# Values of both attentions evicted by ScalarE instead of VectorE, with new opening and closing lists and an earlier load of the second x

**Trace summary.** How to read it: one execution, slowest core, us unless ns; L and a number is a source line. 1 busy time by engine, 2 the same in 40 slices (tenths; PEclk the granted TensorE clock), 3 DMA queues, 4 the chain that set the end, 5 groups by cost and what they waited for, 6 DMA issues and landing times. The chain is left out here.

```text
span 1799.8 us, 37444 instructions
## 1 busy us (share of the span) xinstructions
PE 1756.5 (98%) x12163; PEld 1455.0 (81%) x12163; DVE 1381.2 (77%) x4920; ACT 1110.0 (62%) x3292; POOL 1334.4 (74%) x1117
## 2 busy tenths in 40 slices
PE   7999999999999999999999999999999999999887
PEld 5878888888888888888888888888888888877666
DVE  2243888887878788787888878788787778899993
ACT  1355767666666666666666767666566766667542
POOL 0445898877787777778778777878678778787881
PEclk9999999999999999999999999999999999999999
DMA  9012000000000000000000000000000000000000
GB/s 328 11 35 74 2 16 7 16 13 22 4 22 13 24 13 7 27 7 22 13 25 13 7 28 7 22 13 25 10 8 21 16 22 7 7 19 19 7 13 15
DMA packets 39754, 44.18 MB, mean 25 GB/s; under 512 B 4915, under 2 KB 35417, under 8 KB 39305
## 3 DMA queue, kind: packets, MB, share of 16 engines
q1 hardware_dynamic: 35030, 37.54, 7.0%
q10 hardware_dynamic: 4531, 4.25, 0.8%
HBM read 37.48 MB, written 4.29 MB: 23 GB/s over the span
## 5 line engine op out<-in xcount | busy, mean ns | idle before, releaser
L949 POOL TENSOR_SCALAR work<-work 128x512 f32<-128x512 f32 x256 | 391.8, 1531 | 106.3 <-DVE work L1458 89.4
L953 POOL TENSOR_TENSOR work<-work 128x512 f32<-128x512 f32 x256 | 327.4, 1279 | 108.8 <-ACT work L1191 90.9
L1508 PE MATMUL bank<-work,w 128*128 128x256 f32 x1792 | 406.0, 380 | 0.4 <-ACT work L1043 0.4
L1508 PEld LDWEIGHTS bank<-work,w 128*128 128x128 f32 x1792 | 335.7, 191 | 44.8 <-issue 2.2
L1508 PE MATMUL bank<-work 128*32 128x128 f32 (+4 forms) x4308 | 288.6, 342 | 4.0 <-ACT work L1142 0.9
L1191 ACT ACTIVATE work<-bank,nmc 128x256 f32<-128x256 f32 x512 | 217.5, 488 | 85.8 <-DVE work L1451 74.3
L1508 PE MATMUL bank<-work,wm 128*128 128x256 f32 x1072 | 247.2, 381 | 3.2 <-ACT work L1131 2.6
L1443 DVE MAX8 work<-bank 128x8 f32<-128x256 f32 x512 | 192.8, 418 | 70.7 <-PE bank L1508 70.7
L1508 PEld LDWEIGHTS bank<-work 128*32 128x32 f32 (+2 forms) x4308 | 173.3, 131 | 76.7 <-issue 57.9
L1680 PE MATMUL bank<-ident,work 128*128 128x128 f32 x1536 | 219.6, 275 | 12.3 <-DVE work L1492 5.4
L1508 PEld LDWEIGHTS bank<-work,wm 128*128 128x128 f32 x1072 | 199.8, 191 | 30.8 <-issue 3.7
(11 more groups left out here) (168 smaller groups left out, 2848.1 us busy)
## 6 DMA issues: line engine op xcount, KB each, us to landing
bias_row<-gate_rows SPq DMA_DIRECT2D x48, 128.0 KB, 2.9
gate_row<-gate_rows SPq DMA_DIRECT2D x48, 128.0 KB, 3.0
ctx_in<-in_ctx_dram ACTq DMA_DIRECT2D x15, 256.0 KB, 2.7
work<-in_L_xcond_e_w_dram SPq DMA_DIRECT2D x6, 512.0 KB, 6.3
w<-in_L_xcond_e_w_dram SPq DMA_DIRECT2D x6, 512.0 KB, 9.2
wm<-in_L_xcond_w_m_dram SPq DMA_DIRECT2D x6, 512.0 KB, 5.8
work<-in_L_xcond_w_ada_dram SPq DMA_DIRECT2D x1, 2304.0 KB, 10.4
res<-in_x_dram SPq DMA_DIRECT2D x16, 128.0 KB, 2.1
```

The lines of the kernel that those rows point to most:

```text
L949: g.tensor_scalar(s2[:, k % 2, :], s2[:, k % 2, :], 0.5 * REPLACED, None, ALU.is_le).then_inc(mask_ready.sem, 1)
L953: g.tensor_tensor(e, e, s2[:, k % 2, :], ALU.mult).then_inc(p2_ready.sem, 1)
L1508: return nc.tensor.matmul(out_, lhsT, rhs, start=(k == 0), stop=(k == n - 1))
```

**Old kernel.**

| what | value |
|---|---|
| time, median of 3 (lowest to highest) | 1805.02 us (1804.81 to 1806.63) |
| time of the profiled execution | 1802.46 us |
| its span | 1799.8 us |
| PE busy | 1756.5 us (98%) |
| DVE busy | 1381.2 us (77%) |
| ACT busy | 1110.0 us (62%) |
| POOL busy | 1334.4 us (74%) |
| mean granted clock of TensorE | 0.998 of full speed |

**Reference program.**

```python
# block 0: each sequence with its own context (256 rows) and condition vector
nx = layer_norm(x, gamma, beta)
scores = (nx @ Wq) @ (ctx @ Wk).T * 256 ** -0.5
evidence = softmax(scores) @ (ctx @ Wv)
combined = concat([nx, evidence, cond])
probs = softmax(combined @ router_W + router_b)              # 3 experts, all computed
h = silu(combined @ e_w1[e] + e_b1[e])                       # 512 hidden each
routed = sum_e probs[e] * (h[e] @ e_w2[e] + e_b2[e])
g = sigmoid(silu(combined @ gate_w1 + gate_b1) @ gate_w2 + gate_b2)
x = x + g * (routed @ out_w + out_b)
# block 1: shifts, scales and gates m come from the condition vector
h = ln(x) * (1 + sc_msa) + sh_msa
q, k, v = split(roll(h @ w_qkv + b_qkv, -64))                # windows of 128, 16 heads of 16
x = x + g_msa * (roll(softmax(q @ k.T / 4) @ v, 64) @ w_so + b_so)
h = ln(x) * (1 + sc_mca) + sh_mca
q = h @ w_q + b_q;  k, v = split(ctx @ w_kv + b_kv)
top = top_k(q @ k.T / 4, 16)                                 # softmax over the 16 largest
x = x + g_mca * (softmax(top) @ v[top] @ w_co + b_co)
h = ln(x) * (1 + sc_mlp) + sh_mlp
x = x + g_mlp * (silu(h @ w_m1[:, :1024] + b) * (h @ w_m1[:, 1024:] + b) @ w_m2 + b_m2)
```

**Change tried.** The eviction of `v1` and `v2` moves from VectorE's program to ScalarE's: the same two instructions for each, now ScalarE activations of the kind Copy, with the same waits and signals. In the steady turn they stand behind `q1` and behind `e1_0` of ScalarE's list. The load of the second x stands right behind the first, ahead of the weight `Wv`, instead of behind the experts' second weights. All opening and closing lists are reordered; shown are the first lines of TensorE's opening, and parts of the two closings that hold the moved items. No other computation changes.

```diff
--- before.py
+++ after.py
@@ -52,8 +52,8 @@
     "R2_2@-1",
     "t2_12@-1 hT1@1 e2_15@-1 H1@2",
     "t2_13@-1 x16_3@-1 e2_0@0 M5@-2 t2_14@-1",
-    "k1@1 t2_15@-1 M6@-2 e2_1@0 q1@1 lgT@2 t2_0@0",
-    "e2_2@0 R2_3@-1 e1_0@1 e2_3@0 M7@-2 e1_1@1 H2@2",
+    "k1@1 t2_15@-1 M6@-2 e2_1@0 q1@1 v1@1 lgT@2 t2_0@0",
+    "e2_2@0 R2_3@-1 e1_0@1 v2@0 e2_3@0 M7@-2 e1_1@1 H2@2",
     "t2_1@0 e2_4@0 x16_0@0 lg@2 t2_2@0",
     "e1_2@1 t1_0@1 H3@2 e2_5@0 e1_3@1 t1_1@1",
     "t2_3@0 ctxT@3 e2_6@0 R2_0@0 t1_2@1",
@@ -67,9 +67,9 @@
 ]
 DVE_ORDER = [
     "top0@0 r2b_3@-1 M5@-2",
-    "top1@0 M6@-2 v1@1",
+    "top1@0 M6@-2",
     "top2@0 m1_0@1 m1_1@1 O2_3@-1",
-    "top3@0 v2@0 r2a_0@0 M7@-2 lg@2",
+    "top3@0 r2a_0@0 M7@-2 lg@2",
     "top4@0 m1_2@1 r2b_0@0 m1_3@1",
     "co@-1 top5@0 pr@2 st3@-1 ym0@-2 mix@2",
     "Y0@2 top6@0 m1_4@1 r1_0@1 O2_0@0 m1_5@1",
@@ -120,268 +120,266 @@
 PE_OPENING = [
-    "w_tk w_tq ctxT@0 w_vt w_tv w_wqk nxT@0 w_ev_5 w_ev_1 kp@0 w_ev_2 w_ev_0",
-    "sc@0 w_an w_ev_4 PT@0 w_ev_7 w_ev_3 evT@0 w_tw2_0 w_ev_6 H0@0 w_tw2_1 w_w2_0",
-    "ctxT@1 w_w2_1 w_eb2_0 w_ant H1@0 w_eb2_1 w_rout w_tw2_3 H2@0 w_tw2_2 w_tw2_5 lgT@0",
-    "H3@0 w_tw2_4 H6@0 lg@0 Y0@0 w_w2_2 w_w2_3 H4@0 kp@1 Y1@0 nxT@1 H5@0",
...
+    "w_tv w_vt w_tk w_tq ctxT@0 w_wqk nxT@0 w_ev_5 kp@0 w_ev_2 w_ev_3 w_ev_1",
+    "w_ev_4 sc@0 w_ev_0 w_an w_eb2_0 PT@0 w_rout w_ant w_ev_7 evT@0 w_tw2_0 w_eb2_1",
+    "w_tw2_3 H0@0 w_tw2_2 H1@0 w_tw2_4 ctxT@1 H2@0 H3@0 w_w2_2 w_tw2_1 w_w2_0 w_ev_6",
+    "w_tw2_5 lgT@0 w_ada lg@0 w_w2_3 w_w2_1 H6@0 kp@1 Y0@0 H4@0 H5@0 nxT@1",
...
 ]
...
 ACT_CLOSING = [
-    "t1_1@11 t2_3@10 e2_6@10 R2_0@10 t1_2@11 e1_4@11 H6@12 e1_5@11 t1_3@11 e2_7@10 t2_4@10 t2_5@10",
-    "x16_1@10 H4@12 e1_6@11 R1_0@11 e2_8@10 t1_4@11 t1_5@11 e1_7@11 t2_6@10 e2_9@10 H5@12 t1_6@11",
...
-    "e2_13@15 t2_11@15 t2_12@15 e2_14@15 M4@14 M5@14 R2_2@15 M6@14 e2_15@15 t2_13@15 x16_3@15 t2_14@15",
-    "t2_15@15 M7@14 R2_3@15 hT3@15 M0@15 M1@15 M2@15 M3@15 M4@15 M5@15 M6@15 M7@15",
+    "t2_3@10 e2_6@10 R2_0@10 t1_2@11 e1_4@11 H6@12 e1_5@11 t1_3@11 e2_7@10 t2_4@10 t2_5@10 x16_1@10",
+    "H4@12 e1_6@11 R1_0@11 e2_8@10 t1_4@11 t1_5@11 e1_7@11 t2_6@10 e2_9@10 H5@12 kp@13 t1_6@11",
...
+    "M4@14 t2_12@15 e2_15@15 M5@14 M6@14 t2_13@15 t2_14@15 t2_15@15 x16_3@15 M7@14 R2_3@15 hT3@15",
+    "M0@15 M1@15 M2@15 M3@15 M4@15 M5@15 M6@15 M7@15",
 ]
...
 DVE_CLOSING = [
-    "st0@13 Y1@12 top10@10 zg@12 O1_1@11 top11@10 O2_1@10 nm@13 p0@13 so@11 r2a_2@10 st2@11",
-    "top15@10 O2_2@10 r2a_3@10 top0@11 r2b_3@10 M5@9 top1@11 M6@9 v1@12 top2@11 m1_0@12 m1_1@12",
-    "O2_3@10 top3@11 v2@11 r2a_0@11 M7@9 lg@13 top4@11 m1_2@12 r2b_0@11 m1_3@12 pr@13 co@10",
-    "top5@11 mix@13 st3@10 ym0@9 Y0@13 top6@11 m1_4@12 r1_0@12 O2_0@11 m1_5@12 top7@11 r2a_1@11",
-    "ym1@9 m1_6@12 top8@11 m1_7@12 O1_0@12 r2b_1@11 Y1@13 st0@14 top9@11 r1_1@12 zg@13 top10@11",
-    "O1_1@12 nm@14 top11@11 O2_1@11 so@12 r2a_2@11 p0@14 st2@12 Y2@13 top12@11 M0@10 M1@10",
...
-    "r2a_3@15 M5@14 M6@14 r2b_3@15 M7@14 O2_3@15 co@15 st3@15 ym0@14 ym1@14 M0@15 M1@15",
-    "M2@15 M3@15 M4@15 M5@15 M6@15 M7@15 ym0@15 ym1@15",
+    "st0@13 Y1@12 top10@10 zg@12 O1_1@11 top11@10 O2_1@10 so@11 nm@13 r2a_2@10 p0@13 st2@11",
+    "top15@10 O2_2@10 r2a_3@10 top0@11 r2b_3@10 M5@9 top1@11 M6@9 top2@11 m1_0@12 m1_1@12 O2_3@10",
+    "top3@11 r2a_0@11 M7@9 lg@13 top4@11 m1_2@12 pr@13 r2b_0@11 m1_3@12 co@10 top5@11 mix@13",
+    "st3@10 ym0@9 Y0@13 top6@11 m1_4@12 r1_0@12 O2_0@11 m1_5@12 top7@11 r2a_1@11 ym1@9 m1_6@12",
+    "top8@11 m1_7@12 O1_0@12 r2b_1@11 st0@14 top9@11 r1_1@12 Y1@13 zg@13 top10@11 O1_1@12 nm@14",
+    "top11@11 p0@14 O2_1@11 so@12 r2a_2@11 st2@12 Y2@13 top12@11 M0@10 M1@10 r2b_2@11 M2@10",
...
+    "top15@15 M4@14 O2_2@15 M5@14 r2a_3@15 M6@14 r2b_3@15 O2_3@15 M7@14 co@15 st3@15 ym0@14",
+    "ym1@14 M0@15 M1@15 M2@15 M3@15 M4@15 M5@15 M6@15 M7@15 ym0@15 ym1@15",
 ]
...
@@ -773,7 +771,7 @@
 
         LOADS = [
             (query_key_loaded, [(raw_q, rows(Wq)), (raw_k, rows(Wk))]),
-            ("x", 0),
+            ("x", 0), ("x", 1),
             (value_loaded, [(raw_v, rows(Wv))]),
             (evidence_loaded, [(raw_ev[:, :, e * RH:(e + 1) * RH], rows(e_w1[e, C:2 * C, :])) for e in range(E)]
              + [(raw_ev[:, :, GATE_COL:ROUT_COL], rows(gate_w1[C:2 * C, :])),
@@ -788,7 +786,6 @@
             (out_w_loaded, [(raw_o, rows(out_w))]),
             (gates_loaded, [(wg2[:, :, :], rows(gate_w2)), (gate_b2_all[:, 0, :], row(gate_b2, P)), (out_b_all[:, :], row(out_b, P))]),
             (w2_loaded, [(w2[:, 4 * e:4 * e + 4, :], rows(e_w2[e])) for e in range(E)]),
-            ("x", 1),
             (ada_loaded, [(raw_ada, rows(w_ada))]
              + [(gate_bias[32 * s:32 * s + 32, :], row(b_ada[(3 * s + 2) * C:(3 * s + 3) * C], 32)) for s in range(3)]
              + [(row_bias[32 * s:32 * s + 32, :], row(vec, 32)) for s, vec in enumerate((b_so, b_co, b_m2))]),
@@ -1152,6 +1149,18 @@
                             A(dst[:, c, u, :], dense_bank(name, b)[:, c * T:(c + 1) * T], ACT.Identity,
                               bias=bias[:, u, c:c + 1], scale=half_mask[:, u, :]).then_inc(ready.sem, 1)
 
+                if name in ("v1", "v2"):
+                    va, ready = ((va1, va1_ready), (va2, va2_ready))[k - 1]
+                    if b == 0:
+                        act.wait_ge(gaps_ready, 2)
+                    else:
+                        act.wait_ge(dense_written, dense.at(("PV1_1", "PV2_3")[k - 1], b - 1))
+                    act.wait_ge(dense_written, dense.at(name, b))
+                    for t in range(NT):
+                        A(va[:, t, :, :].rearrange("p h (u d) -> p h u d", u=3)[:, :, 0:3:2, :],
+                          dense_bank(name, b)[:, t * C:(t + 1) * C].rearrange("p (h u d) -> p h u d", h=H // 2, u=2), ACT.Copy)\
+                            .then_inc(ready.sem, 1)
+
                 if name[0:3] == "e1_":
                     if b:
                         act.wait_ge(rs1_ready.sem, rs1_ready.at(b - 1, g // 4 + 1))
@@ -1407,18 +1416,6 @@
                     dve.wait_ge(refined.sem, refined.at(b))
                     dve.wait_ge(xn_ready[0].sem, xn_ready[0].at(b))
                     v.tensor_tensor(x_, acc[:, :, :], x_, ALU.add).then_inc(x1_ready.sem, 1)
-
-                if name in ("v1", "v2"):
-                    va, ready = ((va1, va1_ready), (va2, va2_ready))[k - 1]
-                    if b == 0:
-                        dve.wait_ge(gaps_ready, 2)
-                    else:
-                        dve.wait_ge(dense_written, dense.at(("PV1_1", "PV2_3")[k - 1], b - 1))
-                    dve.wait_ge(dense_written, dense.at(name, b))
-                    for t in range(NT):
-                        v.tensor_copy(va[:, t, :, :].rearrange("p h (u d) -> p h u d", u=3)[:, :, 0:3:2, :],
-                                      dense_bank(name, b)[:, t * C:(t + 1) * C].rearrange("p (h u d) -> p h u d", h=H // 2, u=2))\
-                            .then_inc(ready.sem, 1)
 
                 if name[0:3] == "m1_":
                     dve.wait_ge(S1_written.sem, S1_written.at(b, g + 1))
```

**Predicted.** The prediction took TensorE to bound the steady turns and VectorE the closing. Its terms, 2.5 + 1.5 for the closing and 1.1 + 0.5 for the opening, sum to 5.6 us, giving 1799.4 us, between 1795 and 1804.

**Effect.** Run time stayed within half a per cent, down by 0.37%.

The changed kernel takes 1797.2 us (median of 6, 1795.76 to 1798.81) against 1805.6 us (median of 6, 1801.96 to 1807.17) for the kernel before: ratio 0.9963, 95% interval 0.9953 to 0.9973. It is faster, by 8.4 us in the medians and by 6.7 us by the ratio (4.9 to 8.5 by its interval). The profiled execution took 1795.76 us, its span 1793.9 us, 5.9 us less than the span before. Executions of one kernel differ: the 1799.8 us of the profiled kernel before is one of its shorter spans, their median over 27 executions is 1802.9 us, and the six spans of the changed kernel go from 1793.9 to 1796.3 us.

The account below looks back on a forecast made before the run.

Parts of the forecast that it names:

- The middle gives nothing: Steady turns: TensorE is busy for the whole 50 us, so a copy taken from VectorE shortens nothing; the middle keeps its time.
- The closing gains: Closing: six copies of 0.415 us leave VectorE, 2.5 us on the path; new lists recover 1 to 2 us, counted as 1.5.
- The opening gains 1.1 us: Opening: transposing Wv during TensorE's 5.57 us wait for the first context saves 1.1 us; the remaining list changes save 0.5.
- The rival: ScalarE's fixed order: 32 evictions each hold TensorE's banks 0.2 us longer, 6.4 us in all, ending at 1806 us; no separate chance.

**Why the forecast came out.**

The total was forecast at 5.6 us faster, and it is 6.7 by the ratio and 8.4 in the medians: faster, at 1797.2 us within 1795 to 1804. Of its three steps one held as it was put. The mark used below is the start of the sum on VectorE that ends block 0, which every kernel does once for each sequence.

**The middle gives nothing: right.** The forecast said that TensorE, full there, would gain nothing from a copy taken off VectorE. Block 0's sums of sequences 7 and 11 are 422.88 us apart in both kernels, 105.7 us for each sequence.

**The closing gains because VectorE sheds 2.5 us that were on the path, and the lists add 1.5: wrong in its cause.** The forecast read a busy share of 98.7% as a path. With only the engine changed and the old lists kept, VectorE's busy time in 1650 to 1750 us fell from 98.7 to 96.9 us and the kernel took 1806.49 us against 1804.59 (ratio 1.0014, 1.0005 to 1.0022): the relief became idle time of VectorE, not an earlier end. With the copies on ScalarE throughout, the kernel with the old closing lists had a ratio of 0.9979 and the one with the new lists 0.9963, a distance of 2.9 us, so what the closing gained came with the new order. Its size is open between 1.7 us, by the two profiled spans from sequence 11 on, and 4.7 us, by the medians of two kernels run in one set that differ in the closing lists and in where Wv is transposed; the 4.0 us of the forecast lie in that range. The new order was no gain without the moved copies: with the new lists and the copies back on VectorE that stretch took 622.9 us instead of 611.7, and the whole kernel 1807.49 us. That was one placement of the copies, and others were not tried. Why the new closing order is better the runs do not part further; TensorE waits there for VectorE, ScalarE and GpSimd in turn, for no more than 2.1 us at a time.

**The opening gains 1.1 us by transposing Wv inside the wait for the first context, and 0.5 more: wrong in cause and size.** The opening gave 4.2 us: block 0's sum of sequence 11 starts at 1182.2 instead of 1186.4 us, and with the new opening and the old closing the kernel took 1800.94 us, 3.7 us less than before. It was not Wv: with Wv first TensorE merely waits 9.83 us for it, and with its transposes back behind the context the kernel took 1795.88 us, no slower than the changed one. It was hardly ScalarE either, since with the copies on VectorE 3.5 us of the 4.2 remained at that sum.

**The main cause** of the measured gain is therefore the opening's new order together with the early load of the second x, 4.2 us, which is half of the 8.4 in the medians and more than half of the 6.7 by the ratio; the rest is the new closing order with the copies on ScalarE. The two parts of the opening are not equal partners. The early load in the old order brought 1.3 us as far as sequence 2 and lost them near 289 us, where TensorE fell to half its clock; the whole kernel took 1803.93 us against 1803.83 (ratio 0.9992, 0.9984 to 1.0001). The new order with the late load took 1807.43 us, because VectorE, which has the statistics of the second x near the head of its list, waited 9.52 us for it and TensorE 7.25 us for VectorE. So of the 4.2 us about 1.3 are the load's and 2.9 the order's, which needs the load, if the loss near 289 us is left out; these are single profiled executions. By another division, 1.9 us are idle time of TensorE (14.4 to 12.5 us up to 1250 us) and 2.3 lie inside what the rows count as busy. Of the idle part, a wait of 2.2 us for VectorE's routed sums near 289 us is gone and one of 1.1 us is left. Which of the many moves in the opening lists bring the 2.9 us no run shows.

**The rival, that ScalarE would hold each bank 0.2 us longer and cost 6.4 us: wrong.** ScalarE's copy takes 418 ns in the closing where VectorE's took 415, and the middle did not lengthen by a hundredth of a microsecond. With the engine alone changed, the lag behind the kernel before was 1.1 us at sequence 0, before the first moved copy, and 1.2 us at sequence 14.

So the sum came near by luck: an opening of 1.6 us that measured 4.2, and a closing of 4.0 us that is somewhere from 1.7 to 4.7 and has another cause.

**What to carry to other kernels.**

A high busy share says that an engine is short of slack, not that each microsecond taken from it ends the kernel sooner: with fixed orders on every engine, work that was removed here left a hole until the lists around it were ordered anew. Judge such a bundle by marks, the start of one piece of work that every version does once for each sequence; such marks part opening, middle and closing where busy shares blur them. Compare stretches from more than one execution before calling a difference of 2 or 3 us a gain: the same closing lists took 613.4 us and 616.4 us. And a load that is brought forward and a list that uses it early belong together: apart, the load brought 1.3 us at first and nothing measurable at the end, and the list cost 10 us.

**What the runs showed of the hardware.**

The granted clock of TensorE is part of the closing's time. From sequence 11 to the end the kernel before took 613.4 us in one execution and, with only the second x loaded earlier, 616.4 us in another (1803.2 - 1186.8), with the same lists in that stretch. The 3.0 us all lie behind the sum of sequence 15 (190.8 and 193.8 us). While TensorE worked there, windows of 2 us show half the clock at one place in the first, from 1736 to 1744 us, and at three in the second, from 1684 to 1690, 1704 to 1714 and 1748 to 1754 us. Two of these windows in the first:

```profile
1704.00:1714.00 10.00, 8.09 (x40) 5.21 (x39) 10.00 (x43) 4.87 (x12) 7.55 (x7) 1.00 0.03 9
1736.00:1744.00 8.00, 8.00 (x41) 4.38 (x34) 7.48 (x35) 3.30 (x8) 5.91 (x6) 0.57 0.00 0
```

and in the second:

```profile
1704.00:1714.00 10.00, 8.51 (x28) 5.28 (x28) 9.93 (x40) 3.56 (x10) 7.71 (x6) 0.66 0.05 13
1736.00:1744.00 8.00, 5.99 (x56) 3.72 (x57) 7.96 (x35) 3.82 (x11) 6.23 (x5) 1.00 0.00 0
```

Added up, that is 6.8 and 13.6 us at half the clock. Half the difference is 3.4 us, an estimate of its cost, and the two stretches differ by 3.0. The other executions fit it: of the 27 of the kernel before, the 11 with a mean clock of 0.998 or more had spans of 1800.7 us on average, the other 16 of 1803.9.

A wait as short as 2.24 us can be followed by the lower level, 1.2 GHz, and need not be. With the second x early, TensorE had issued 44 small matmuls (32 rows by 256 columns) in 2.17 us and then waited 2.24 us; the next 3 us were granted 0.50. The kernel before has the same matmuls and a wait of 2.23 us at the same place, and was granted all of the clock:

```profile
289.00:292.00 3.00, 1.74 (x12) 1.67 (x13) 3.00 (x11) 1.12 (x7) 2.62 (x3) 1.00 0.00 0
```

The late second x shows the plain case, idle for 7.25 us and then 0.50. The Trainium skill, TensorE: Matmul & The Clock Gate, section HAM oscillation — how this bites in real kernels, describes waits for data that throttle the array to half rate, so that the work behind them starts cold. The trace agrees for the wait of 7.25 us; for the two of 2.2 us it shows both outcomes.

Loads that were issued first on one queue held back one of another. With the three pieces of the second x ahead of Wv, SyncE issues Wv at 5.44 us instead of 3.54, behind the first context, which ScalarE issues at 4.92 us in both kernels; the context landed 3.5 us after its issue instead of 7.0. What else runs at that moment differs too: before the context's issue SyncE had issued Wq, Wk, the first x and Wv and begun the experts' weights in the kernel before, and only Wq, Wk and pieces of 128 and 64 KB of the two x in the changed one. The lists play no part in it: with the new lists and the second x late again the context took 7.1 us. These are the rows of the transfers (size, us from issue to landing), kernel before:

```profile
ctx_in<-in_ctx_dram ACTq DMA_DIRECT2D x1, 256.0 KB, 7.0
```

and changed kernel:

```profile
ctx_in<-in_ctx_dram ACTq DMA_DIRECT2D x1, 256.0 KB, 3.5
```

The Trainium skill, DMA: Bandwidth & Descriptors, section Issuing engines are not separate DMA queues, says that transfers started by different engines run on the same 16 DMA engines and interleave. The trace agrees: the context's time to land halved when less had been issued ahead of it by the other engine.
